# Second attention: scores computed a second time, transposed, in place of turning the probabilities

## The edit

The scores are computed twice. `rows` computes them by queries, in sets of two banks (four banks in two halves), and VectorE takes only their maxima. Four small DMAs a pair bring the maxima into one row of `qq`, so that the product gives score minus maximum. `columns` computes the scores by keys, 128 keys by 512 columns (two heads by 256 queries) into one of two banks; ScalarE's exponential evicts them, with the mask as its bias for each key. Blocks 0 to 8 are split into `prob_hi` (one unit of three blocks by ScalarE, two by VectorE) and `prob_lo` (GpSimd); blocks 9 to 12 stay whole and multiply V in float32. V gets a group of ones, so the sums come out of `pv`, 512 columns at a time. Each engine has its own ordered list, laid out on a time axis of 13 steps a pair. The diff, cut to its core:

```diff
+    for n in range(pairs):
+        at = KT * n
+        for j in range(8):
+            put("pe", at - 18.3 + 1.6 * j, "rows", n, j)
+            put("dve", at - 17.3 + 1.6 * j, "max", n, j)
+        for j in range(2):
+            put("dve", at - 11.85 + 6.4 * j, "top", n, j)
+            put("sp", at - 11.8 + 6.4 * j, "top", n, j)
+        for c in range(KT):
+            put("pe", at + c - LEAD, "columns", n, c)
+            put("act", at + c + 0.5, "exp", n, c)
+            put("pe", at + 13.7 + (0.65 * c if c < SPLIT else 0.65 * SPLIT + 1.2 * (c - SPLIT)), "pv", n, c)
+        put("act", at + 4.2, "high", n, 0)
+        put("dve", at + 6.8, "high", n, 1)
+        put("dve", at + 9.8, "high", n, 2)
+        for j, low in enumerate((5.7, 8.6, 11.5)):
+            put("pool", at + low, "low", n, j)
+        put("act", at + 25.3, "take", n)
...
+UNITS = [range(0, 3), range(3, 6), range(6, 9), range(9, 13)]
...
+        prob = sb("prob", [P, SPLIT, PAIR])
+        prob_whole = [sb(f"prob_whole{i}", [P, WHOLE, PAIR]) for i in range(2)]
...
+                            sp.dma_start(f(qq[n // 2 % 2][TOP:TOP + 1, n % 2 * 2 + j, q * P:(q + 1) * P]),
+                                         f(top[:, n % 2, j * QT + q:j * QT + q + 1])).then_inc(top_in, 16)
...
+                    elif kind == "low":
...
+                        nc.gpsimd.tensor_tensor(prob_lo[:, k, :], prob[:, k, :], f(prob_hi[:, k, :]),
+                                                ALU.subtract).then_inc(low_ok, 1)
...
-                    elif kind == "turn":
-                        pe.wait_ge(exp_ok, b * TILES + n + 1)
-                        for i, k in enumerate(KGROUPS[j]):
-                            mm = nc.tensor.transpose(ps[:, i * P:(i + 1) * P], prob[n % PROBS][:, k * P:(k + 1) * P],
-                                                     ident[:, :])
...
+                        pe.wait_ge(exp_ok, nb * CHUNK + n * KT + j + C)
+                        nc.tensor.matmul(ps_c[:, (n * KT + j) % CBANKS, :], kk[g % 2][0:TOP + 1, j * P:(j + 1) * P],
+                                         qq[g % 2][0:TOP + 1, n % 2 * 2:n % 2 * 2 + 2, :].rearrange("p h s -> p (h s)"),
+                                         start=True, stop=True).then_inc(columns_full, 1)
...
+                        if unit < 3:
+                            nc.tensor.matmul(ps_o[:, :], v, prob_hi[:, j, :], start=j == 0, stop=False)
+                            mm = nc.tensor.matmul(ps_o[:, :], v, prob_lo[:, j, :], start=False, stop=False)
+                        else:
+                            mm = nc.tensor.matmul(ps_o[:, :], f(v), prob_whole[n % 2][:, j - SPLIT, :], start=False,
+                                                  stop=j == KT - 1)
...
+                        nc.scalar.activation(to, ps_c[:, (n * KT + j) % CBANKS, :], ACT.Exp,
+                                             bias=bias[:, j:j + 1], scale=1.0).then_inc(exp_ok, 1)
...
+                        nc.vector.tensor_reduce(tops[:, n % 2, j // 2, j % 2:j % 2 + 1],
+                                                ps_s[:, j % SBANKS, :, 0:CW], AX.XY, ALU.max).then_inc(scored, 1)
...
+                        nc.vector.tensor_tensor(prob_hi[:, k, :], prob[:, k, :], prob[:, k, :], ALU.max).then_inc(high_dve, 1)
```

More of the change, by code:

```diff
@@ L65, in stand @@
     eng.sem_inc(passed, 1)
[L68 to L78, removed]
 CW0 = KT * SQ
@@ L1017 @@
 HD1, NH1, G1, HPG1 = 16, 16, 4, 4
-PAD = -3.0e38
+ROWS = 4 * HD1
+TOP, OFF = ROWS + 4, ROWS + 5
+FAR = 2.0 ** 100
+PAIR = 2 * S
 def second_plan():
[L1026 to L1063, removed]
@@ L1066, in second_attention, with put @@
-def second_attention(nc, x, out, ctxT, mask, alibi, wq, wkv, wo):
[L1071 to L1076, removed]
+    pairs, begin = NH1 // 2, 24
+    LEAD = 1.2
+    work = {e: [] for e in ("pe", "act", "dve", "pool", "sp")}
+    def put(e, at, kind, n=0, j=0):
+        work[e].append((at + KT * pairs, (kind, n, j, 1)) if at < begin else (at, (kind, n, j, 0)))
@@ new lines, in second_plan @@
+    put("sp", -79, "load_x")
+    put("sp", -78, "load_ctx")
+    put("sp", -77, "load_mask")
+    put("dve", -64, "ln")
+    put("pool", -63.5, "rstd")
+    put("dve", -63, "xn")
+    put("pe", -61, "xt")
+    put("act", -60, "xt")
+    put("pe", -58.4, "qp")
+    put("act", -57.4, "qp")
+    for j, at in enumerate((-54, -38.5, -35.5, -32.5)):
+        put("pe", at, "kv", 0, j)
+        put("act", at + 1, "kv", 0, j)
+    put("pool", -43.8, "pad")
+    put("act", -44.2, "queries")
+    put("pool", -43.7, "queries")
@@ new lines, in second_plan @@
+    put("act", 0, "bias")
+    put("pool", 21, "keep")
+    for g in range(G1):
+        at = 26 * (g - 1)
+        put("act", at - (10.6 if g else 4.9), "keys", g)
+        put("pool", at - (10 if g else 4.4), "keys", g)
+        for i, (kind, j) in enumerate((("kt", 0), ("qt", 0), ("kt", 1), ("kt", 2), ("kt", 3), ("qt", 1))):
+            put("pe", at + 0.6 + 1.2 * i, kind, g, j)
+            put("act", at + 1.6 + 1.2 * i, kind, g, j)
+    for j in range(4):
+        put("act", (4.8, 6.8, 8.8, 13.4)[j], "values", 0, j)
@@ new lines, in second_plan @@
+    put("pool", -24, "values")
+    for n in range(pairs):
[16 more added lines that the diff above has]
+        put("act", at + 25.3, "take", n)
@@ new lines, in second_plan @@
+    last = KT * pairs
+    for j in range(2):
+        for i, kind in enumerate(("spread", "inv", "gather", "norm")):
+            put("dve", last + 0.4 + 13 * j + 0.8 * i, kind, j)
+    for q in range(QT):
+        put("pe", last + 18.2 + 2 * q, "wo", q)
+        put("dve", last + 19.2 + 2 * q, "wo", q)
+    put("sp", last + 22, "store")
+    return {e: [s for _, s in sorted(w, key=lambda x: x[0])] for e, w in work.items()}
+UNITS = [range(0, 3), range(3, 6), range(6, 9), range(9, 13)]
+SPLIT, WHOLE = 9, 4
@@ L1078, in second_attention @@
+HIGH = {"act": (0,), "dve": (1, 2)}
+def second_attention(nc, x, out, ctxT, mask, alibi, wq, wkv, wo):
+    orders = second_plan()
+    ring = Ring(orders["pe"], ("xt", "kv", "qp", "kt", "qt", "wo"), 1)
+    PAIRS = NH1 // 2
+    CHUNK = PAIRS * KT
+    ROWSETS = 2 * QT * CHUNKS // 2
+    SBANKS, CBANKS = 2, 2
+    C, CP = 1, 8
     with ExitStack() as ctx:
@@ L1110, in second_attention @@
-        ps_t = ctx.enter_context(nc.psum_tensor("a1_ps_t", [P, TURN_BANKS, BANK], F32))
+        ps_s = ctx.enter_context(nc.psum_tensor("a1_ps_s", [P, SBANKS, 2, BANK], F32))
+        ps_c = ctx.enter_context(nc.psum_tensor("a1_ps_c", [P, CBANKS, BANK], F32))
+        ps_t = ctx.enter_context(nc.psum_tensor("a1_ps_t", [P, BANK], F32))
         ps_o = ctx.enter_context(nc.psum_tensor("a1_ps_o", [P, BANK], F32))
[L1113 to L1121, removed]
@@ L1131, in is_free, with all_full, batches, chunks @@
         def is_free(eng, part, b, step, done):
-            bank = ring.bank(part, step)
-            eng.wait_ge(bank_free[bank], ring.tenants(part, b, step) + done + C)
-            return ps_t[:, bank, :]
+            eng.wait_ge(bank_free, ring.tenants(part, b, step) + done + C)
+            return ps_t[:, :]
         def is_full(eng, part, b, step):
             eng.wait_ge(bank_full, ring.before(part, b, step) + 1 + C)
-            return ps_t[:, ring.bank(part, step), :]
-        def batches(eng, body):
-            body(0, -1, [s for s in steps if s[-1]])
+            return ps_t[:, :]
+        def all_full(eng, part, b):
+            eng.wait_ge(bank_full, ring.before(part, b) + C)
+        def batches(eng, order, body):
+            body(0, -1, [s for s in order if s[-1]])
             if B > 1:
                 with eng.Fori(0, B - 1) as b:
-                    body(1, b, steps)
-            body(2, B - 1, [s for s in steps if not s[-1]])
+                    body(1, b, order)
+            body(2, B - 1, [s for s in order if not s[-1]])
+        def chunks(j):
+            return slice(KGROUPS[j][0], KGROUPS[j][-1] + 1)
+        def unit_of(c):
+            return [u for u in range(4) if c in UNITS[u]][0]
+        def high_of(eng, pair, u):
+            if u in HIGH["act"]:
+                eng.wait_ge(high_act, pair * len(HIGH["act"]) + HIGH["act"].index(u) + 1)
+            else:
+                eng.wait_ge(high_dve, pair * len(HIGH["dve"]) + HIGH["dve"].index(u) + 1)
+        def units(u):
+            return slice(UNITS[u][0], UNITS[u][-1] + 1)
+        def lanes(n):
+            g = n // 2
+            return slice(g * P // G1, (g + 1) * P // G1), slice(n % 2 * 2, n % 2 * 2 + 2)
         block = ctx.enter_context(nc.Block())
@@ L1175, in _, with batch @@
-            batches(sp, batch)
+            def batch(part, b, order):
+                for kind, n, j, nxt in order:
+                    nb = b + nxt
+                    if kind == "load_x":
+                        sp.wait_ge(x_kept, nb + C)
+                        stand(sp, sp_passed)
+                        sp.dma_start(x_in[:, :, :], x[nb].rearrange("(t p) h -> p t h", p=P)).then_inc(x_in_s, 16)
```

(204 more changed lines are left out.)

266 lines of the change are left out of this document (67 added, 199 removed).

## The program it belongs to

```python
x = x + first_attention(layernorm(x), ctx)      # 16 heads of 128
x = x + first_ffn(layernorm(x))
# third: 16 heads of 16, 4 groups of keys, 1601 keys a batch
scores = Q @ K.T / 4 + slope * (key - query);  scores = where(mask, scores, lowest)
w = softmax(scores);  x = x + concat_heads(w @ V) @ Wo
x = x + second_ffn(layernorm(x))
```

## The kernel as it stood

| what | value |
|---|---|
| time, median of 3 runs | 4079.55 us (4074.56 to 4081.53) |
| profiled execution, its own time | 4078.58 us, span 4076.5 us |
| busy over the span | PE 88%, DVE 73%, ACT 69%, POOL 43% |
| 2900 to 3000 us (second attention) | PE 92.31, DVE 77.55, ACT 74.31, POOL 22.00 us of 100; granted PE clock 0.98 |
| 3600 to 3700 us (its end, second FFN) | PE 44.58, DVE 53.44, ACT 25.29, POOL 28.20 us of 100; granted PE clock 0.66 |

### Its profile

How to read it: one execution, slowest core, us unless ns; L and a number is a source line. 1 busy time by engine, 2 the same in 40 slices (tenths; PEclk the granted TensorE clock), 3 DMA queues, 4 the chain that set the end, 5 groups by cost and what they waited for, 6 DMA issues and landing times. The chain is left out here.

```text
span 4076.5 us, 82051 instructions
## 1 busy us (share of the span) xinstructions
PE 3580.4 (88%) x24716; PEld 3291.5 (81%) x24716; DVE 2955.8 (73%) x5523; ACT 2804.1 (69%) x5843; POOL 1745.4 (43%) x1239
## 2 busy tenths in 40 slices
PE   5999999999999999999857798999989999974994
PEld 4888888988889888899746687888878878864994
DVE  4777777777778777777569588788887887863553
ACT  4777777777777777777612487787777778743773
POOL 2666666665666666666600311201102011006665
PEclk9999999999999999999988899999999999986997
DMA  4656656556565565655510100000000000024663
GB/s 136 171 137 155 162 142 178 140 156 162 131 181 143 153 164 133 173 153 145 132 48 17 57 1 26 26 1 26 1 26 26 2 26 2 4 85 184 226 226 118
DMA packets 247966, 425.46 MB, mean 104 GB/s; under 512 B 53168, under 2 KB 220080, under 8 KB 241968
## 3 DMA queue, kind: packets, MB, share of 16 engines
q1 hardware_dynamic: 203456, 356.81, 30.9%
q10 hardware_dynamic: 40960, 54.56, 5.1%
q0 software_dynamic: 3072, 8.39, 0.6%
HBM read 176.86 MB, written 39.32 MB: 53 GB/s over the span
## 5 line engine op out<-in xcount | busy, mean ns | idle before, releaser
L412 POOL TENSOR_TENSOR a_pt_lo<-a_pt_lo,a_pt_hi 128x768 fp32r<-128x768 f32 (+1 forms) x512 | 1012.4, 2010 | 674.9 <-ACT a_pt_hi L592 674.9
L1471 DVE TENSOR_TENSOR a_pt_lo<-a_ps_t,a_pt_hi 128x384 fp32r<-128x384 f32 (+1 forms) x1024 | 571.9, 585 | 183.2 <-ACT a_pt_hi L1412 181.9
L1412 ACT CAST a_pt_hi<-a_ps_t 128x384 fp32r<-128x384 f32 (+1 forms) x1024 | 469.7, 515 | 162.5 <-PE a_ps_t L1334 160.2
L697 DVE CUSTOM_DVE_ANT_0 a_prob<-a_ps_s,a_mask 128x832 f32<-128x832 f32 x512 | 506.7, 1012 | 95.9 <-PE a_ps_s L427 50.4
L686 DVE STREAM_TRANSPOSE a_prob<-a_prob 128x1664 f32<-128x1664 f32 x256 | 486.0, 1899 | 55.9 <-ACT a_prob L597 35.5
L1334 PE MATMUL a_ps_t<-a_ident,a_prob 128*128 128x128 f32 x3328 | 498.0, 284 | 26.2 <-DVE a_pt_lo L1471 15.5
L1489 DVE CUSTOM_DVE_ANT_0 a_prob<-a_ps_s,a_mask 128x804 f32<-128x804 f32 x512 | 486.7, 988 | 42.6 <-PE a_ps_s L1327 20.3
L597 ACT ACTIVATE a_prob<-a_prob,a_negmax 128x1664 f32<-128x1664 f32 x256 | 432.0, 1688 | 113.1 <-DVE a_negmax L704 82.9
L425 PE MATMUL a_ps_o<-a_pt_hi,a_v_hi 128*128 128x256 f32 x1664 | 484.5, 291 | 20.3 <-POOL a_pt_lo L412 19.4
L1334 PEld LDWEIGHTS a_ps_t<-a_ident,a_prob 128*128 128x128 f32 x3328 | 375.1, 144 | 128.4 <-DVE a_pt_lo L1471 91.4
L426 PE MATMUL a_ps_o<-a_pt_hi,a_v_lo 128*128 128x256 f32 x1664 | 473.0, 284 | 0.0
(11 more groups left out here) (278 smaller groups left out, 8725.4 us busy)
## 6 DMA issues: line engine op xcount, KB each, us to landing
a_pt_lo<-a_prob SPq DMA_DIRECT2D x1536, 104.0 KB, 3.0
a_pt_lo<-a_prob ACTq DMA_DIRECT2D x512, 104.0 KB, 3.2
f_w_raw<-in_w SPq DMA_DIRECT2D x23, 1536.0 KB, 6.4
f_w_raw<-in_w SPq DMA_DIRECT2D x23, 768.0 KB, 8.1
a_wq_g<-in_wq SPq DMA_DIRECT2D x32, 512.0 KB, 3.7
a_wo_g<-in_wo SPq DMA_DIRECT2D x32, 512.0 KB, 3.6
ctx_own<-in_ctxT SPq DMA_DIRECT2D x8, 1664.0 KB, 8.2
a_ctx_lo<-ctx_own SPq DMA_DIRECT2D x8, 1664.0 KB, 8.6
```

What stands on the lines that cost most here:

```text
L412: nc.gpsimd.tensor_tensor(lo, f(lo), f(hi), ALU.subtract).then_inc(pt_low, 1)
L697: nc.vector.tensor_tensor_reduce(prob[head % SIDES][:, q, k].rearrange("p (c k) -> p c k", c=2), ps_s[:, 2 * c:2 * c + 2, 0:CW0], maskt[:, ...
L1412: nc.scalar.copy(pt_hi[head % 2][:, k0:k0 + w, q * P:(q + 1) * P], ps[:, 0:w * P].rearrange("p (k s) -> p k s", k=w)).then_inc(high_ok, 1)
L1471: nc.vector.tensor_tensor(pt_lo[head % 2][:, k0:k0 + w, q * P:(q + 1) * P], ps_t[:, bank, 0:w * P].rearrange("p (k s) -> p k s", k=w), f(p ...
```

## Measured

The edit saved 0.97% of the run time.

The kernel after took 4038.90 us, median of 4 runs (4036.69 to 4040.59), against 4078.94 us for the kernel before: a ratio of 0.9903, 95% interval 0.9885 to 0.992. The second attention itself lasted from 2267.5 to 3590.0 us of the trace, 1322 us in place of 1359.

The account below looks back on a forecast made before the run. TensorE was to set the pace with 15.5 us of work in 16.6 us a pair, the other engines below it; 4.4 us saved for each of 64 pairs, 284 us, gave 3795 us (3715 to 3885).

Parts of the forecast that it names:

- the order by steps: Engines' ordered lists in the second attention: each keeps a step or more of slack, so 16.6 us a pair is expected.
- Where the change acts no engine is full: Second attention before the change: TensorE nearly 17 of 21.0 us a pair, VectorE and ScalarE busy 75 to 78%.
- nearly 17 of 21.0 us: TensorE's work a pair before: turns 6.0, 256-column products 5.6, score products 2.7, projections and key turns about 2.5 us.
- 0.167 us a score product: TensorE's price for a score product of 402 columns before the change, 0.42 ns a column; 16 make 2.7 us.
- 15.5 us a pair: TensorE after the change: transposed 2.8, split 3.8, whole 3.7, row scores 2.7, rest 2.5 us; sets the pace.
- The turns and their evictions: Before the change, 52 block turns a pair cost TensorE 6.0 us; the change removes them and both evictions.
- The way to a slower kernel: Single-buffer chain or the maxima's small DMAs hold TensorE up: 23 us a pair, about 4210 us; chance of slower 0.05.

## Review

### Why the prediction was wrong

The forecast was 3795 us (3715 to 3885), 284 us saved; measured were 4038.90 us, 40 saved. The direction was right, the size was not.

- **Main cause: "the order by steps leaves each a step or more of slack, so I expect 16.6 us a pair, some 93% of TensorE's rate".** A pair took 19.87 us: 3.3 us more, times 64 pairs 209 of the 244 us that are missing. The largest part that a run shows is a wait between VectorE and GpSimd, which a sum of busy times can't hold. VectorE made its high units (three blocks rounded into `prob_hi`) with an operation on two SBUF inputs. 92 of 128 began while GpSimd subtracted a low unit (for `prob_lo`), and ended 1.61 us after GpSimd's end; over all 128 a unit took 2.77 us on average and up to 4.52 us, in place of 1.75 us alone. The maxima queue behind them, TensorE's row scores wait for the maxima's banks, and behind such stops its granted clock fell to half: 2.63 us a pair against 0.85 before. Of the 30 times that it fell between 2500 and 3450 us, the longest stop just before was one for the maxima in 18; with the reduction told next it fell 9 times, never behind such a stop. With the same values from a reduction over an axis of one element, as long as the other operation alone but never waiting, the kernel took 3962.89 us: 76 us faster, with TensorE's work unchanged, 0.78 us a pair at half clock, 18.69 us a pair. That is 1.2 of the 3.3 us.
- **"Where the change acts no engine is full", TensorE with "nearly 17 of 21.0 us".** The forecast saved 1.3 us a pair of TensorE's work (16.8 to 15.5 us) and 3.1 us of its standing (4.2 to 1.1 us). There was no such room: before the change neither a product nor a weight load ran for only 1.57 of 21.06 us, and half clock cost about 0.43 us. One price behind the 17 us was misread: 0.167 us a score product is a quarter of the 0.67 us that the rows give for four weight loads. The four products themselves (the line below, from the same timeline) took 0.98 us and began 0.19 to 0.27 us apart, and after the change 402 columns took 0.186 us. What is left beside standing and half clock fell by 2.2 us a pair (19.1 to 16.9), more than forecast; standing and half clock rose from 2.0 to 3.0 us, and with the reduction came to 1.8.

```profile
2912.33 0.98 PE L1327 MATMUL a_ps_s<-a_kk,a_qq 128*128 128x402 f32 x4
```

- **Two banks for the transposed scores.** TensorE also stood 0.84 us a pair until ScalarE had emptied one of the two PSUM banks, mostly where ScalarE takes two finished heads out between exponentials. In a kernel with the maxima over half the keys, four banks in place of two turned 3937.03 into 3892.50 us: 45 us. With all the maxima no run had four.
- **TensorE "comes to 15.5 us a pair and sets the pace".** Its own work was mis-sized by 0.7 us (16.2 us): 512 columns cost 0.23 us, not the 0.213 us scaled from the 0.167 us for 402, and 402 columns 0.186 us. And it doesn't set the pace alone: with the four whole blocks in one fp32r pass, 2.5 us a pair less, the kernel took 4061.81 us, slower, with 2.65 us a pair of stops (1.68 without this) and 6.40 us at half clock (2.63). With VectorE's high units made by a plain copy as well it took 3989.47 us, still above the copy alone (3968.98 us). In both, TensorE's saving came back as stops and clock.
- **The stage's ends were taken as equal.** Pairs saved 1.19 us times 64, 76 us, the stage only 37; most of the missing time that isn't in the pairs lies here. The pipeline fills longer: the first output projection began at 2501.1 us of the trace, against 2466.4, and TensorE ran at half clock from 2296.5 to 2340.8 us (2296.8 to 2307.0 before).
- **What held.** The turns and their evictions went; GpSimd's unit took 3.6 us (3.7 expected); ScalarE needed 13.4 us a pair (13 expected), though an exponential took 0.69 us and not 0.59; VectorE, with its waits, was at 14.1 us (12 to 13) and GpSimd at 13.4 us (12.7), so all three stayed below TensorE's work. The way to a slower kernel did not come about: the maxima's small DMAs held TensorE's transposed products up for 3.9 us in 1100 us.

So the 3.3 us a pair are 1.2 us for the wait between VectorE and GpSimd, 0.7 us of other standing and half clock beyond the 1.1 us allowed, 0.7 us of TensorE's work by its distances, and 0.7 us open. In each kernel with the change, TensorE's own work, stops and half of the half-clock time come to 0.5 to 0.9 us less than the pair. That rest is not explained, nor what part of the stops the clock itself causes: no run changed the clock alone.

The Trainium skill, page "TensorE: Matmul & The Clock Gate", section "A second HAM failure mode: psum-queue depth-cycling", tells of a kernel that cycles through PSUM banks, where small idles between groups of matmuls make the clock swing between its two levels and cost throughput. This trace shows the same swing, with 2.63 us of 19.87 us a pair at half clock and 1.68 us of stops. But the sum of the stops doesn't tell the clock: before the change 1.57 us of stops went with 0.85 us at half clock.

### What to carry to other kernels

Before pricing a saving, measure how long the engine really stands: here 1.57 of 21.06 us, where a sum of prices had left 4.2. Take a price from the starts of neighbouring products, not from the length of a merged row. Then look for queues that meet in another way than by data: an in-order VectorE unit that waits for GpSimd delays whatever small work another engine needs from behind it. Where VectorE and GpSimd work on SBUF side by side, give VectorE a form that was seen not to wait, even if it is no shorter: here the reduction over an axis of one element, while the plain copy, also of one input, did wait. In this kernel a lighter handoff paid (76 us for the producer's queue, 45 us for more banks), and 2.5 us a pair taken from TensorE alone cost 23 us.

### What the hardware showed that I had not expected

- VectorE's operation on two SBUF inputs, begun within GpSimd's subtraction, ended 1.61 us after it every time (92 units, 1.613 to 1.619 us from the 5th to the 95th percentile); a plain copy, 0.95 us alone, ended 0.82 us after it (86 units); a reduction of one input took 1.73 to 1.76 us throughout, and GpSimd beside it 3.43 to 3.51 us. The wait goes both ways: the 22 low units that began within a two-input high unit took 4.51 to 5.00 us and ended 3.31 to 3.34 us after it. The Trainium skill, page "SBUF — State Buffer", section "Who interferes with whom", says that only the port pair which VectorE and GpSimd share causes contention, and as an exclusive lock. The Trainium skill, page "GPSIMD Engine Reference", section "8. Key points", names VectorE's two-input and two-port operations as those that contend. The trace agrees as far as it goes: whichever of the two-input operation and the subtraction began second took about its whole time after the first had ended, and the reduction waited for nothing. Which ports the copy takes no run shows.
- TensorE with less to do was slower: 2.5 us a pair less work, 23 us more time, granted clock 0.84 in place of 0.93 between 2600 and 3200 us.
